# Checking the attention mask through six buffers instead of two, and all of it before self attention starts

**Profiler page.** The page is one execution under the profiler, slowest core; times in us unless marked ns, Lnnn a source line. Parts: engine busy times, 40 slices in busy tenths (PEclk is TensorE's granted clock), DMA queues, the critical chain, the costliest instruction groups (busy, mean ns, idle before and its releaser), DMA issues. The chain is left out here.

```text
span 1639.4 us, 31639 instructions
## 1 busy us (share of the span) xinstructions
PE 1389.7 (85%) x11762; PEld 861.7 (53%) x11762; DVE 1250.8 (76%) x3906; ACT 975.8 (60%) x1579; POOL 418.0 (25%) x315
## 2 busy tenths in 40 slices
PE   8999889998999998999967898688859868657746
PEld 4555556665665665666644575366336426423313
DVE  1221189998888997989987899898975785777993
ACT  6778667776675775777752443265564666533530
POOL 4100112232121222222221221222332333333350
PEclk9999999999997997999978899779979988877777
DMA  7745342344202302202105122115354356134230
GB/s 151 171 113 122 79 91 56 76 92 92 29 26 53 53 15 41 53 14 41 40 2 171 52 73 83 52 39 149 117 136 128 98 156 160 59 84 110 65 91 7
DMA packets 96856, 132.68 MB, mean 81 GB/s; under 512 B 20192, under 2 KB 80872, under 8 KB 93744
## 3 DMA queue, kind: packets, MB, share of 16 engines
q1 hardware_dynamic: 96688, 130.50, 32.3%
HBM read 124.95 MB, written 5.51 MB: 80 GB/s over the span
## 5 line engine op out<-in xcount | busy, mean ns | idle before, releaser
L1357 ACT ACTIVATE attn_arena<-ps 128x1024 f32<-128x1024 f32 x512 | 496.5, 1022 | 207.7 <-PE ps L418 206.3
L1951 DVE MATCH_REPLACE8 attn_late<-attn_top,attn_late 128x256 f32<-128x256 f32 x1024 | 411.5, 410 | 0.0
L1948 DVE MAX8 attn_top<-attn_late 128x8 f32<-128x256 f32 x1024 | 381.3, 414 | 23.8 <-ACT attn_late L1379 23.8
L418 PE MATMUL ps<-attn_arena 32*128 32x256 f32 x4096 | 375.5, 410 | 8.1 <-ACT attn_arena L1357 4.3
L418 PEld LDWEIGHTS ps<-attn_arena 32*128 32x128 f32 x4096 | 253.7, 189 | 75.8 <-issue 42.7
L432 PE MATMUL ps<-attn_arena 128*32 128x256 f32 x4096 | 282.4, 393 | 1.4 <-issue 0.7
L1222 POOL TENSOR_SCALAR attn_late<-attn_late 128x512 f32<-128x512 f32 x64 | 95.7, 1495 | 603.1 <-DVE attn_late L1951 603.1
L432 PEld LDWEIGHTS ps<-attn_arena 128*32 128x32 f32 x4096 | 109.0, 110 | 136.3 <-issue 77.2
L693 PE MATMUL ps<-attn_arena 128*128 128x256 f32 x512 | 134.4, 410 | 21.8 <-ACT attn_arena L1459 21.6
L1504 ACT ACTIVATE attn_arena<-attn_late,attn_arena 128x255 f32<-128x255 f32 x256 | 107.9, 496 | 75.3 <-DVE attn_late L1789 36.6
L671 PE MATMUL ps<-attn_arena,attn_q 128*128 128x512 f32 x256 | 134.8, 659 | 17.3 <-ACT attn_arena L1445 11.3
(11 more groups left out here) (237 smaller groups left out, 1578.1 us busy)
## 6 DMA issues: line engine op xcount, KB each, us to landing
attn_arena<-ctxT SPq DMA_DIRECT2D x124, 256.0 KB, 4.8
attn_arena<-maskT SPq DMA_DIRECT2D x32, 512.0 KB, 4.5
attn_arena<-ctx SPq DMA_DIRECT2D x32, 512.0 KB, 4.1
attn_late<-rows SPq DMA_DIRECT2D x256, 64.0 KB, 2.3
attn_arena<-ctxV SPq DMA_DIRECT2D x15, 1024.0 KB, 13.3
attn_late<-wide SPq DMA_DIRECT2D x64, 128.0 KB, 3.0
attn_early<-wide SPq DMA_DIRECT2D x64, 128.0 KB, 3.5
wide<-attn_early SPq DMA_DIRECT2D x16, 256.0 KB, 2.9
```

What stands on the lines that cost most here:

```text
L418: mm = pe.matmul(ps[:, first + j - 2 * i, u * S:(u + 1) * S], kx[n % 2][rows, k0:k0 + P], qpad[rows, n % GROUPS, b * S:(b + 1) * S], start ...
L1357: act.activation(probs[m % 2][:, 2 * i:2 * i + 2], ps[:, first:first + 2, :], ACT.Exp, scale=1.0 / 16.0).then_inc(exp_done, 1)
L1948: dve.max(top[:, t, turn], s[:, i, t] if turn == 0 else work[:, i, t]).then_inc(picked, 1)
L1951: dve.match_replace(work[:, i, t], top[:, t, turn], s[:, i, t] if turn == 0 else work[:, i, t], LOW).then_inc(picked, 1)
```

**Old kernel.**

| | before |
|---|---|
| time, median of 3 runs (lowest to highest) | 1626.27 us (1622.43 to 1626.83) |
| profiled execution, time / span of its trace | 1640.98 us / 1639.4 us |
| PE busy | 1389.7 us (85%) |
| DVE busy | 1250.8 us (76%) |
| ACT busy | 975.8 us (60%) |
| POOL busy | 418.0 us (25%) |
| mask loads | 32 of 512 KB, median 4.5 us from issue to landing |

**Task.**

```python
def _L0_xattn_ref(values, keys, queries, mask, Wv, Wk, Wq, Wo, bo):
    ...
    energy = jnp.einsum('nqhd,nkhd->nhqk', q, k)
    energy = jnp.where(mask == 0, jnp.float32(-1e+20), energy)
    attn = jax.nn.softmax(energy * (1.0 / E ** 0.5), axis=3)
    ...

def _L0_attn_ref(x, Wq, bq, Wk, bk, Wv, bv, Wo, bo):
    ...
    scores = jnp.einsum('bhqd,bhkd->bhqk', q, k) / scale
    top_scores, top_idx = jax.lax.top_k(scores, TOP_K)
    ...
```

**Patch.** Six buffers hold mask pieces: the two of before and four in the tile `late`, columns 2048 to 6143, which self attention uses for scores, exponentials and the top-64 search. The first six pieces are loaded ahead of the weights, the others after the second, third and fourth of the later key groups. DVE checks three pieces in one period and two in the next, from the sixth period (p = -14) on, so that the last is checked at p = -2. ScalarE's first copy of self-attention scores waits for all 32 checks. Five semaphores become two (three of ScalarE's early copies count on one); the waits they carry stay the same.

```diff
@@ -103,7 +103,8 @@
 MASK_PIECE = 1024
 FIRST_KT = 8
 INTRO = {4: 1, 6: 2, 8: 3}
-MASK_LAG = 4
+MASK_LAG = 5
+MASKS_HELD = 6
 MASK_PIECES = B * S * SK // (P * MASK_PIECE) // B
 SMALLEST, LARGEST = 1.0e-12, 1.0e12
@@ -185,9 +186,9 @@
         values = [region(3 + i).rearrange("p (k v) -> p k v", k=KT) for i in range(2)]
         probs = [region(5 + i).rearrange("p (j s) -> p j s", j=HG) for i in range(2)]
         qpad = region(7).rearrange("p (g s) -> p g s", g=GROUPS)
-        mstage = [region(8 + i).bitcast(I32) for i in range(2)]
         early = sb("early", [P, 8832])
         late = sb("late", [P, 7232])
+        mstage = [part.bitcast(I32) for part in (region(8), region(9), *(late[:, start:start + MASK_PIECE] for start in (2048, 3072, 4096, 5120)))]
 
         def cut(tile, start, *shape):
             size = math.prod(shape)
@@ -338,18 +339,18 @@
 
         x_loaded = [sem(f"x_loaded{b}") for b in range(B)]
         fold_loaded, wo_loaded, v_placed = sem("fold_loaded"), sem("wo_loaded"), sem("v_placed")
-        fold_made, fold_copied = sem("fold_made"), sem("fold_copied")
+        first_made, first_copied = sem("first_made"), sem("first_copied")
         kx_zeroed = sem("kx_zeroed")
         consts, ident_ready, w_zeroed, w_loaded = sem("consts"), sem("ident_ready"), sem("w_zeroed"), sem("w_loaded")
         var_ready, rstd_ready, xn_ready = sem("var_ready"), sem("rstd_ready"), sem("xn_ready")
-        x0_ready, x0_turned, x0_copied = sem("x0_ready"), sem("x0_turned"), sem("x0_copied")
-        q_made, q_first, q_copied, bo0_added, bo_added = sem("q_made"), sem("q_first"), sem("q_copied"), sem("bo0_added"), sem("bo_added")
+        x0_ready = sem("x0_ready")
+        q_made, q_copied, bo0_added, bo_added = sem("q_made"), sem("q_copied"), sem("bo0_added"), sem("bo_added")
         dve_step, pool_step, passed = sem("dve_step"), sem("pool_step"), sem("passed_pool")
 
         k_loaded = [sem(f"k_loaded{i}") for i in range(2)]
         k_first, v_first = [sem(f"k_first{i}") for i in range(2)], [sem(f"v_first{i}") for i in range(2)]
         v_loaded, values_ready = sem("v_loaded"), sem("values_ready")
-        mask_loaded, mask_checked = [sem(f"mask_loaded{i}") for i in range(2)], sem("mask_checked")
+        mask_loaded, mask_checked = [sem(f"mask_loaded{i}") for i in range(MASKS_HELD)], sem("mask_checked")
         scores_made, exp_done, pv_done, acc_copied = sem("scores_made"), sem("exp_done"), sem("pv_done"), sem("acc_copied")
         misc_made, misc_taken = sem("misc_made"), sem("misc_taken")
         checked, bad_ready = sem("checked"), sem("bad_ready")
@@ -959,10 +959,10 @@
 
             def load_mask(i):
                 b, piece = i // MASK_PIECES, i % MASK_PIECES
-                if i >= 2:
-                    sp.wait_ge(mask_checked, i - 1)
+                if i >= MASKS_HELD:
+                    sp.wait_ge(mask_checked, i - MASKS_HELD + 1)
                 part = a["maskT"][b].rearrange("k q -> (k q)").rearrange("(p n) -> p n", p=P)
-                sp.dma_start(mstage[i % 2], part[:, piece * MASK_PIECE:(piece + 1) * MASK_PIECE]).then_inc(mask_loaded[i % 2], 16)
+                sp.dma_start(mstage[i % MASKS_HELD], part[:, piece * MASK_PIECE:(piece + 1) * MASK_PIECE]).then_inc(mask_loaded[i % MASKS_HELD], 16)
 
             sp.dma_start(X[:, 0:T, :], x[0]).then_inc(x_loaded[0], 16)
             sp.dma_start(wqd, a["wq0d"]).then_inc(fold_loaded, 16)
@@ -975,6 +975,8 @@
             load_group(1)
             for b in range(1, B):
                 sp.dma_start(X[:, b * T:(b + 1) * T, :], x[b]).then_inc(x_loaded[b], 16)
+            for i in range(MASKS_HELD):
+                load_mask(i)
             sp.wait_ge(w_zeroed, 4)
             for w, name in ((wq, "wq1T"), (wk, "wk1T")):
                 for c in range(C):
@@ -995,9 +997,8 @@
             for n in range(B * GROUPS):
                 if 0 < n < B * GROUPS - 1:
                     load_group(n + 1)
-                for i in range(CROSS_PER * n - MASK_LAG + 3, CROSS_PER * n - MASK_LAG + CROSS_PER + 3) if n else range(3):
-                    if i < B * MASK_PIECES:
-                        load_mask(i)
+                for i in {1: range(MASKS_HELD, 14), 2: range(14, 24), 3: range(24, B * MASK_PIECES)}.get(n, ()):
+                    load_mask(i)
             def load_keys(n):
                 b, m = n // CTX_CHUNKS, n % CTX_CHUNKS
                 if n >= CHUNKS_HELD:
@@ -1374,6 +1375,8 @@
 
             def take_scores(p):
                 act.wait_ge(s_made, p + 1)
+                if p == 0:
+                    act.wait_ge(mask_checked, B * MASK_PIECES)
                 if p >= 2:
                     act.wait_ge(picked, PICKS * (p - 2) + 4)
                 act.copy(s[:, p % 2].rearrange("p t k -> p (t k)"), S_).then_inc(s_copied, 1)
@@ -1644,10 +1647,10 @@
                 return dve.tensor_scalar(out[:, 1], x[:, 1], mv[:, 1, 0:1], rstd[:, 1:2], ALU.subtract, ALU.mult)
 
             def check_mask(i):
-                dve.wait_ge(mask_loaded[i % 2], 16 * (i // 2 + 1))
+                dve.wait_ge(mask_loaded[i % MASKS_HELD], 16 * (i // MASKS_HELD + 1))
                 if i:
                     dve.wait_ge(mask_checked, i)
-                dve.tensor_scalar(mjunk[:], mstage[i % 2], 0.0, 0.0, ALU.is_equal, ALU.add, accum_out=mzero[:, i // MASK_PIECES, i % MASK_PIECES:i % MASK_PIECES + 1]).then_inc(mask_checked, 1)
+                dve.tensor_scalar(mjunk[:], mstage[i % MASKS_HELD], 0.0, 0.0, ALU.is_equal, ALU.add, accum_out=mzero[:, i // MASK_PIECES, i % MASK_PIECES:i % MASK_PIECES + 1]).then_inc(mask_checked, 1)
 
             def divide(b, g):
                 dve.wait_ge(misc_made, misc["acc", b, g] + 1)
@@ -1873,8 +1876,12 @@
                         dve.tensor_scalar(A, A, -1.0, None, ALU.mult).then_inc(a_ready, 1)
                     for b in batches(-6, p):
                         ssm_norms(b)
-                if turn == 2 and 0 <= p - FIRST_P - MASK_LAG < B * MASK_PIECES:
-                    check_mask(p - FIRST_P - MASK_LAG)
+                k = p - FIRST_P - MASK_LAG
+                turns = (2, 5) if k % 2 else (2, 5, 7)
+                if k >= 0 and turn in turns:
+                    i = 5 * (k // 2) + 3 * (k % 2) + turns.index(turn)
+                    if i < B * MASK_PIECES:
+                        check_mask(i)
                 for b in range(B):
                     after = 2 * (CROSS_PER * p - CTX_SLOT[b]) + turn
                     for m in range(CTX_CHUNKS // 2 - 1):
```

More of the change, by code:

```diff
@@ L405, in cross_scores @@
                 if m == 0:
-                    pe.wait_ge(q_first, 1)
+                    pe.wait_ge(first_copied, 3)
                 if m == 1:
@@ L791, in _ @@
             pe.wait_ge(fold_loaded, 32)
-            pe.matmul(ps[:, 5, 0:2 * P], wqd, wkd.rearrange("p c s -> p (c s)"), start=True, stop=True).then_inc(fold_made, 1)
+            pe.matmul(ps[:, 5, 0:2 * P], wqd, wkd.rearrange("p c s -> p (c s)"), start=True, stop=True).then_inc(first_made, 1)
             pe.wait_ge(ident_ready, 1)
@@ L797, in _ @@
                     mm = pe.transpose(ps[:, 7, c * S + t * P:c * S + (t + 1) * P], xn[:, t, c * P:(c + 1) * P], ident[:])
-            mm.then_inc(x0_turned, 1)
-            pe.wait_ge(fold_copied, 1)
-            pe.wait_ge(x0_copied, 1)
+            mm.then_inc(first_made, 1)
+            pe.wait_ge(first_copied, 2)
             def first_queries(groups):
@@ L1512, in _ @@
             flat_c = lambda tile: tile.rearrange("p c s -> p (c s)")
[L1514 to L1517, removed]
+            act.wait_ge(first_made, 1)
+            act.copy(Mpad[:].rearrange("p c s -> p (c s)"), ps[:, 5, 0:2 * P]).then_inc(first_copied, 1)
+            act.wait_ge(first_made, 2)
+            act.copy(flat_c(xnT), ps[:, 7, :]).then_inc(first_copied, 1)
             act.wait_ge(q_made, 1)
-            act.copy(qpad[:, 0, 0:S], ps[:, 4, 0:S]).then_inc(q_first, 1)
+            act.copy(qpad[:, 0, 0:S], ps[:, 4, 0:S]).then_inc(first_copied, 1)
             for p in range(FIRST_P, LAST_P):
```

**After the run.** New time over old: 0.9898, so faster.

| | before | changed |
|---|---|---|
| median of 20 runs (lowest to highest) | 1630.75 us (1622.43 to 1650.68) | 1612.01 us (1600.06 to 1626.46) |
| ratio | | 0.9898, 95% interval 0.9877 to 0.9920 |
| span of the profiled execution, its mean PE clock | 1639.4 us, 0.900 | 1606.5 us, 0.909 |
| DVE busy | 1250.8 us | 1252.1 us |
| PE busy | 1389.7 us | 1375.3 us |

The kernel became 1.0% faster, 16.6 us by the ratio. DVE's work is unchanged, only moved.

What follows compares the result with a forecast made beforehand. The prediction took DVE as the limit from p = 0 on, with PE nearly as full: 20.6 us removed, capped by PE at about 12, less PE's transitions, 9 us gained, intro neutral; 1617 us, range 1605 to 1627.

Steps and rivals of the forecast that it cites:

- DVE looks like the limit: Self attention, from p = 0 on: DVE busy 38.4 to 40.0 us of 40 in four of five windows.
- all 20.6 us: Self attention: DVE work of the 17 mask checks moved to the intro, 20.6 us, not expected back in full.
- The direct wait that the forecast read, 3.8 us: Self attention: PE waited directly for the self-attention weights, at the end of DVE's chain, only 3.8 us.
- Capped at 12 us by PE's idle time: 220 to 420 us: PE busy 188.1 us of 200, so at most 11.9 us gained; 9 taken after PE's transitions.
- The intro should be neutral: Intro: first six loads delay weights used only from the eighth period on; DMA has room at 79 to 171 GB/s.
- The profile's busy share of DVE, a tenth or two: Intro: DVE busy only a tenth or two, so 17 more checks fit there under PE and ACT.
- The fear that a burst of mask pieces would delay keys or query copies: Intro: PE stalls by more than the gain, time ends at 1634 us; slower by over 0.3% given 0.08.

**Why the prediction was right in its direction and short in its size.**

Forecast were 1617 us against 1626.27 us, 9 us gained; measured 1612.01 against 1630.75 us, by the ratio 16.6 us gained (1.0%). The main cause: the kernel gains in three places, and the removal of DVE work from self attention, on which the forecast rested, is less than half. Compared at the same mean PE clock, on lines fitted through each kernel's times, the two lie 14.0 us apart (1627.4 and 1613.4 us): 5 to 7 us are DVE work, 3 to 6 us PE stalls that came with mask loads while self attention ran, and about 5 us the intro, each good to 1 us or so. "Heads 0 to 14" below is the time from the first head of self attention to the fifteenth, 182.7 us before and 177.6 us changed.

- "DVE looks like the limit, but not all 20.6 us come back, because PE is nearly as full." Right, and even more so. Ten of the fourteen heads took 11.8 to 12.5 us with and without a check. With 17 redundant checks put back into the changed kernel the ratio to the kernel before stayed at 0.989, and at equal clock they cost 5.1 us of their 20.7; a second 17 cost 14.5 us more. PE paces most heads with one check each, DVE with two: PE's waits for the end of DVE's chain went from 0.2 us to 6.8 and then 19.0. The direct wait that the forecast read, 3.8 us, was the best size for this term: cutting the checks of the kernel before to 8 columns took 3.6 us off heads 0 to 14 (6.6 us at equal clock).
- "Capped at 12 us by PE's idle time, less some; I take 9." This is the step that went wrong: PE's idle time was treated as one reserve that DVE's work had caused. It was two. Of 11.9 us, 4.6 us were two waits for issue (2.5 and 2.1 us), which stayed at 2.6 and 1.6 us when the checks were cut to 8 columns. The 2.1 us came from 512 KB mask loads running together with key and value transfers, which SyncE's in-order queue had itself held back for 8 to 9 us behind a mask check. With late groups and mask loads put back, and no check on DVE, a stall of 1.8 us at the same matmul returned, a wait of 2.8 us stood near 395 us, and 6.1 us at equal clock were lost; with late groups alone, or with 17 evenly spread loads alone, no time was. The 2.5 us are mask traffic in part only: 1.7 us stayed with the mask loads cut to 8 columns, and 1.1 us with late groups alone. The gain in self attention was near the forecast (9.3 us with loads and checks both made small), but for a cause of which the forecast named only half, so that agreement is in part luck; so is the nearness of 1617 to 1612 us, as the forecast started from 1626.27 us and 20 runs gave 1630.75.
- "The intro should be neutral." Wrong, by 4.7 us, the rest of the 14.0. DVE stood 3.9 us waiting for the first mask piece behind the weights, ahead of its copies of the queries, and PE waited 1.3 us for those; with two pieces loaded ahead of the weights that period shrank from 13.0 to 11.6 us. Two more places lie in the traces, and no experiment isolated them. The eleventh period went from 10.3 to 8.8 us, with a wait for issue of 1.2 us gone from PE. The fourteenth took 9.5 us in three profiles with the old order and 11.3 to 12.9 in three others, behind a wait for issue of 2.1 us that is missing in all profiles with the new order (8.9 to 9.8 us). The profile's busy share of DVE, a tenth or two, had hidden the first of these: an idle engine can still be late.
- The fear that a burst of mask pieces would delay keys or query copies did not come true, though DMA was busy 92% from 100 to 150 us. DVE still waited 6.7 us for a mask piece between 60 and 230 us, but from 48 to 212 us PE did not wait for DVE.
- Not in the forecast: the clock. Over all runs the mean granted clock was 0.904 before and 0.910 changed, and the times of the two kernels move by 13.4 and 13.8 us per 0.01; so the means lie 22.5 us apart, 8.5 us more than at equal clock. What brings the changed kernel the higher clock was not isolated. Fewer stalls of PE would do it, but a stall of 2.6 us at the same point was followed by 20 us at the low clock in one run and by none in another.

**What to carry to other kernels.**

Split the idle time of the pacing engine by its releaser before using it as a cap: what is put down to issue belongs to no other engine, and here part of it went when transfers moved. When side loads share an in-order queue with the main ones, look at when the main ones are issued and not only at bandwidth, and load ahead whatever a lightly busy engine must have before its next piece of urgent work. Where runs of a kernel spread with the clock, compare stretches of the trace whose clock is the same, and fits at equal clock; single spans here differed by twice the gain of the ratio.

**What the runs showed of the hardware.**

- A wait of PE for issue, 1.3 to 2.1 us in the middle of four like matmuls, stood in all five profiles with 512 KB loads around a late 2 MB group, and in none of eight without, among them one with the group alone as late. The profile counts it to no engine.
- Waits for issue come without mask loads too. Behind the branch past the general mask code of the first batch PE waited 2.9 to 3.9 us in every profile, in the changed kernel 3.2 us with no mask load left and a DMA share of 0.11 from 180 to 186 us.
- MAX8 and MATCH_REPLACE8 are shown as 0.41 us each, but two MAX8 in a row take 0.74 us together in the timeline. Sums of shown durations overstate DVE's load.
- The granted clock falls or stays after equal waits of PE, here of 2.6 us. Where it fell, between 505 and 520 us, PE did 36 to 40 matmuls in 5 us instead of 62 to 68, and the head took 24.3 us instead of 15.3.
